# Four quadrants of 375 keys each instead of 384, 384, 384 and 348, by loading nine rows of each third again

## What was changed

From step 2 on (EVEN = 2), each quadrant gets 375 keys. In each third and batch, nine rows (the last of the four in partitions 29 to 31 of quadrants 0, 1 and 2) are loaded once more into the partitions 125 to 127, in three places each, over the rows that landed there. This takes six small transfers of nine rows of 2 KB each step; each waits until the 1 MB load of its third and batch has landed, and all six have to land before the first transpose of the step. Scores are then taken over 3x125 contiguous columns in each quadrant; the nine places in each quadrant that are left out are set once to a very low value, by a memset in step 1 that waits for the copies of the transposed probabilities. Transposes of the probabilities, their copies and the attention work on 128 partitions instead of 125.

```diff
--- before.py
+++ after.py
@@ -17,6 +17,7 @@
 RING = 4
 AHEAD = 11
 EARLY = 6
+EVEN = 2
 LOW = -1e30
 
 
@@ -36,7 +37,9 @@
     MAIN = Q // 16 * 16
     REST = Q - (QUADS - 1) * QUAD
     GAPS = QUAD - REST
-    assert Q * KT_N == S and KPG == C and 96 < Q < 128 and T <= HALF and STEPS % 2 == 0 and 6 <= AHEAD <= SLOTS < J
+
+    COLS = GK // QUADS
+    assert Q * KT_N == S and KPG == C and GAPS == QUADS - 1 < KPG and COLS == KPG * QUAD - GAPS and T <= HALF and STEPS % 2 == 0 and 6 <= AHEAD <= SLOTS < J
 
     x_v = x.rearrange("(n b) t d -> n b t d", b=2)
     out_v = out.rearrange("(n b) t d -> n b t d", b=2)
@@ -54,6 +57,8 @@
 
         def sem(name):
             return stack.enter_context(nc.semaphore(name))
+
+
 
 
         keys = [sb(f"keys{i}", [128, GROUPS, 2, KPG, D]) for i in range(2)]
@@ -146,7 +151,8 @@
         b_loaded = sem("b_loaded")
         sign_loaded = sem("sign_loaded")
         first_loaded = [sem(f"first_loaded{g}") for g in range(GROUPS)]
-        keys_loaded = [sem(f"keys_loaded{i}") for i in range(2)]
+        keys_loaded = [[sem(f"keys_loaded{i}_{g}") for g in range(GROUPS)] for i in range(2)]
+        keys_moved = [sem(f"keys_moved{i}") for i in range(2)]
         x_norm_loaded = sem("x_norm_loaded")
         x_res_loaded = sem("x_res_loaded")
         out_stored = sem("out_stored")
@@ -259,16 +265,26 @@
                     at = p * (2 * S) + (b * S + g * GK)
                     if is_last(p) and b == 1 and g == GROUPS - 1:
                         src = ctx_rows[at:at + GK, :].rearrange("(q k) d -> q (k d)", k=KPG)
-                        sp.dma_start(dst[0:MAIN], src[0:MAIN]).then_inc(keys_loaded[par], 16)
-                        sp.dma_start(dst[MAIN:Q], src[MAIN:Q]).then_inc(keys_loaded[par], 16)
+                        sp.dma_start(dst[0:MAIN], src[0:MAIN]).then_inc(keys_loaded[par][g], 16)
+                        sp.dma_start(dst[MAIN:Q], src[MAIN:Q]).then_inc(keys_loaded[par][g], 16)
                     else:
                         src = ctx_rows[bass.ds(at, 128 * KPG), :].rearrange("(q k) d -> q (k d)", k=KPG)
-                        sp.dma_start(dst, src).then_inc(loaded or keys_loaded[par], 16)
+                        sp.dma_start(dst, src).then_inc(loaded or keys_loaded[par][g], 16)
 
             def load_x(p, dst, loaded):
                 src = x_v[bass.ds(p, 1)].rearrange("n b t d -> (n b) t d")
                 for b in range(2):
                     sp.dma_start(dst[b * HALF:b * HALF + T, :], src[b]).then_inc(loaded, 16)
+
+            def move_keys(p, g):
+                par = p % 2
+
+                sp.wait_ge(keys_loaded[par][g], (p // 2 + par) * 32 + (16 if is_last(p) and g == GROUPS - 1 else 0))
+                for b in range(2):
+                    at = p * (2 * S) + b * S + g * GK
+                    rows = ctx_rows[at:at + GK, :].rearrange("(q k) d -> q k d", k=KPG)[REST:REST + GAPS * QUAD, KPG - 1, :]
+                    sp.dma_start(keys[par][Q:128, g, b, 0:GAPS, :],
+                                 rows.rearrange("(i m) d -> i m d", m=QUAD)[:, 0:GAPS, :]).then_inc(keys_moved[par], 16)
 
             def store(p):
                 dst = out_v[bass.ds(p, 1)].rearrange("n b t d -> (n b) t d")
@@ -298,11 +314,16 @@
                 load_x(u, x_norm, x_norm_loaded)
 
             def step(p, par, half):
+                if not (is_first(p) or is_last(p, 0)) and p + 1 >= EVEN:
+                    move_keys(p + 1, 0)
                 if not is_first(p):
                     sp.wait_ge(x1_ready, p)
                     load_x(p, x_res, x_res_loaded)
                 if p < 3:
                     next_x(2 * p + 2)
+                if not (is_first(p) or is_last(p, 0)) and p + 1 >= EVEN:
+                    move_keys(p + 1, 1)
+                    move_keys(p + 1, 2)
                 if not is_first(p):
                     sp.wait_ge(result_ready, p)
                     store(p - 1)
@@ -426,8 +447,8 @@
                 act.wait_ge(probsT_full, p * GROUPS + g + 1)
                 if is_first(p):
                     act.wait_ge(signs_split, C)
-                copy(probsT[0:Q, KPG * g:KPG * (g + 1), :],
-                     bank[0:Q, 0:KPG * R].rearrange("q (k r) -> q k r", r=R)).then_inc(probsT_copied, 1)
+                copy(probsT[:, KPG * g:KPG * (g + 1), :],
+                     bank.rearrange("q (k r) -> q k r", k=KPG)[:, :, 0:R]).then_inc(probsT_copied, 1)
 
             def y_to_quadrants(p):
                 act.wait_ge(x1n_turned_ready, p + 1)
@@ -510,7 +531,11 @@
             def turns(p, par, half, js):
 
                 if js[0] == 0:
-                    dve.wait_ge(keys_loaded[par], half * 96 + par * 96 + (16 if is_last(p) else 0))
+                    if p >= EVEN:
+                        dve.wait_ge(keys_moved[par], (p - EVEN) // 2 * 96 + 96)
+                    else:
+                        for g in range(GROUPS):
+                            dve.wait_ge(keys_loaded[par][g], 32)
                 for j in js:
                     turn(p, par, half, j)
 
@@ -744,6 +769,12 @@
                 if not first:
                     finish(p - 1, 1 - par)
                 row_sums(p)
+                if p == EVEN - 1:
+
+                    dve.wait_ge(probsT_copied, (p + 1) * GROUPS)
+                    nc.vector.memset(
+                        scores[:, :, 0:KT_N * QUAD].rearrange("p i (g c) -> p i g c", g=GROUPS)[:, :, :, COLS:KPG * QUAD],
+                        LOW).then_inc(psum_set, 1)
                 if first:
                     turns(*nxt, (0, 1, 2, 3))
                 elif not last:
@@ -828,8 +859,9 @@
                     bank = (bank_b[:, :], scores[:, 0, :], scores[:, 1, :])[g]
 
                     pe.wait_ge(exp_ready, p * GROUPS + (1 if g == 0 else GROUPS))
+
                     for k in range(KPG):
-                        mm = pe.transpose(bank[0:Q, k * R:(k + 1) * R], probs[0:R, KPG * g + k, 0:Q], ident[0:R, 0:R])
+                        mm = pe.transpose(bank[:, k * 128:k * 128 + R], probs[0:R, KPG * g + k, :], ident[0:R, 0:R])
                     mm.then_inc(probsT_full, 1)
 
             def attend(p, par):
@@ -844,8 +876,8 @@
                         pe.wait_ge(result_ready, p)
                     for k in range(KPG * g, KPG * (g + 1)):
                         for b in range(2):
-                            mm = pe.matmul(attended[b * HALF:b * HALF + T, :], probsT[0:Q, k, b * HALF:b * HALF + T],
-                                           keys[par][0:Q, g, b, k - KPG * g, :], start=(k == 0), stop=(k == KT_N - 1))
+                            mm = pe.matmul(attended[b * HALF:b * HALF + T, :], probsT[:, k, b * HALF:b * HALF + T],
+                                           keys[par][:, g, b, k - KPG * g, :], start=(k == 0), stop=(k == KT_N - 1))
                     mm.then_inc(attended_group, 1)
 
             def score(p):
@@ -855,22 +887,29 @@
                     pe.wait_ge(q_spread_act, p * 10)
                 if not is_first(p):
                     pe.wait_ge(exp_ready, p * GROUPS)
+                if p == EVEN:
+                    pe.wait_ge(psum_set, 2)
                 for j in range(J):
                     if is_first(p) and j % QUADS == 0:
                         pe.wait_ge(first_q_spread_act, 8 * (j // QUADS) + 8)
                         pe.wait_ge(first_q_spread_dve, 2 * (j // QUADS) + 2)
                     pe.wait_ge(turned_ready, p * J + j + 1)
                     for i in range(QUADS):
-                        n = REST if i == QUADS - 1 else QUAD
                         rows = slice(QUAD * i, QUAD * (i + 1))
-                        columns = scores[:, i, 0:KT_N * QUAD].rearrange("p (g k c) -> p g k c", g=GROUPS, c=QUAD)
                         for b in range(2):
                             if j % QUADS == i:
                                 q = queries_of[rows, place(p), j // QUADS, b, :]
                             else:
                                 q = qT[rows, (j - i) % QUADS - 1, j // QUADS, b, :]
-                            mm = pe.matmul(columns[b * HALF:b * HALF + T, :, :, 0:n], q,
-                                           turned[rows, j % SLOTS, :, b, :, 0:n], start=(j == 0), stop=(j == J - 1))
+                            columns = scores[b * HALF:b * HALF + T, i, 0:KT_N * QUAD]
+                            if p >= EVEN:
+                                columns = columns.rearrange("p (g c) -> p g c", g=GROUPS)[:, :, 0:COLS]
+                                k_rows = turned[rows, j % SLOTS, :, b, :, :].rearrange("p g k c -> p g (k c)")[:, :, 0:COLS]
+                            else:
+                                n = REST if i == QUADS - 1 else QUAD
+                                columns = columns.rearrange("p (g k c) -> p g k c", g=GROUPS, c=QUAD)[:, :, :, 0:n]
+                                k_rows = turned[rows, j % SLOTS, :, b, :, 0:n]
+                            mm = pe.matmul(columns, q, k_rows, start=(j == 0), stop=(j == J - 1))
```

## What the kernel has to compute

```python
# x: (32, 56, 512), ctx: (32, 1500, 512), float32
def layer(x, ctx, Wq, bq, Wk, bk, sign, scale):
    xn = layernorm(x)
    Q = xn @ Wq.T + bq
    K = ctx @ Wk.T + bk
    attn = softmax(Q @ K.T / sqrt(512))       # over the 1500 keys
    x = x + attn @ ctx                        # the raw ctx rows are the values
    return x + (layernorm(x) @ sign) * softplus(scale)
```

## Where the time went without the edit

| what | before |
|---|---|
| median of 3 runs | 496.21 us (495.55 to 497.02) |
| the profiled execution | 495.8 us, span 494.2 us |
| busy: TensorE / VectorE / ScalarE | 484.1 us (98%) / 387.6 us (78%) / 303.4 us (61%) |
| chain that ended last | PE 81%, DMA 8%, DVE 6%, ACT 2% |
| the two largest lines of that chain | attention (L847) 31%, scores (L872) 28% |
| DMA, whole span | 115.65 MB, mean 234 GB/s |
| start of the issue of the last store | 491.9 us |

### Profiler output for the unedited kernel

The page is one execution under the profiler, slowest core; times in us unless marked ns, Lnnn a source line. Parts: engine busy times, 40 slices in busy tenths (PEclk is TensorE's granted clock), DMA queues, the critical chain, the costliest instruction groups (busy, mean ns, idle before and its releaser), DMA issues.

```text
span 494.2 us, 13365 instructions
## 1 busy us (share of the span) xinstructions
PE 484.1 (98%) x5690; PEld 275.4 (56%) x5690; DVE 387.6 (78%) x624; ACT 303.4 (61%) x796; POOL 32.1 (7%) x92
## 2 busy tenths in 40 slices
PE   7999999999999999999999999999999999999997
PEld 4565464574736556473645647474655647364545
DVE  2798989879888969888896978888797777778623
ACT  3295668556684966667595766668486626456420
POOL 1100010101001010000101000000100000000000
PEclk9999999999999999999999999999999999999999
DMA  8996855918567391937649193855819284680000
GB/s 280 419 378 277 326 234 188 383 45 336 213 246 324 131 417 61 377 155 295 273 154 409 53 411 131 319 230 202 367 53 423 94 341 190 255 294 20 21 19 19
DMA packets 22336, 115.65 MB, mean 234 GB/s; under 512 B 3481, under 2 KB 3705, under 8 KB 9993
## 3 DMA queue, kind: packets, MB, share of 16 engines
q1 hardware_dynamic: 21776, 114.75, 59.8%
q10 hardware_dynamic: 502, 0.06, 0.1%
HBM read 111.13 MB, written 3.67 MB: 232 GB/s over the span
## 4 chain that ended last, share of the span: by engine, by line
PE 81%; DMA 8%; DVE 6%; ACT 2%; SPq 1%; issue 1%; DVEq 0%
PE attended L847 31%; PE scores L872 28%; PE bank_c L811 8%; DMA keys<-in_ctx 5%; DVE turned L505 3%; PE scores L832 2%; PE bank_a L882 2%; PE bank_a L881 2%; PE bank_a L885 2%; PE scores L902 2%; DMA x_norm<-in_x 2%; DMA keys<-in_L_xattn_Wq 2%; ACT probs L419 1%; DVE gmax L586 1%; PE bank_b L832 1%
## 5 line engine op out<-in xcount | busy, mean ns | idle before, releaser
L505 DVE STREAM_TRANSPOSE turned<-keys 128x768 f32<-128x768 f32 x244 | 219.4, 947 | 3.3 <-DMA keys<-in_ctx 2.3
L872 PE MATMUL scores<-turned,qT 32*56 32x384 f32 (+1 forms) x3072 | 171.0, 478 | 0.8 <-DVE turned L505 0.7
L847 PE MATMUL attended<-keys,probsT 125*56 125x512 f32 x768 | 168.2, 594 | 0.9 <-ACT probsT L378 0.9
L872 PE MATMUL scores<-turned,queries_of 32*56 32x384 f32 (+1 forms) x1024 | 162.2, 478 | 0.0
L378 ACT ACTIVATE probs<-probs 32x128 f32<-32x128 f32 (+1 forms) x240 | 72.1, 300 | 75.5 <-DVE probs L626 70.0
L872 PEld LDWEIGHTS scores<-turned,qT 32*56 32x56 f32 x3072 | 90.2, 124 | 50.3 <-issue 20.6
L847 PEld LDWEIGHTS attended<-keys,probsT 125*56 125x56 f32 x768 | 52.5, 130 | 104.4 <-issue 102.8
L378 ACT ACTIVATE qT<-queries_of 32x448 f32<-32x448 f32 (+2 forms) x182 | 95.6, 525 | 8.5 <-DVE queries_of L578 2.3
L872 PEld LDWEIGHTS scores<-turned,queries_of 32*56 32x56 f32 x1024 | 63.0, 124 | 26.3 <-issue 18.2
L419 ACT ACTIVATE probs<-scores,ebias 120x512 f32<-120x512 f32 x48 | 32.5, 685 | 52.1 <-DVE ebias L593 52.1
L378 ACT ACTIVATE xnT<-xn_turned 32x128 f32<-32x128 f32 (+1 forms) x192 | 56.4, 294 | 8.1 <-DVE xn_turned L548 3.6
(11 more groups left out here) (120 smaller groups left out, 339.7 us busy)
## 6 DMA issues: line engine op xcount, KB each, us to landing
keys<-in_ctx SPq DMA_DIRECT2D x95, 1024.0 KB, 8.6
x_norm<-in_x SPq DMA_DIRECT2D x32, 112.0 KB
x_res<-in_x SPq DMA_DIRECT2D x32, 112.0 KB
out<-x1n SPq DMA_DIRECT2D x30, 112.0 KB
keys<-in_ctx SPq DMA_DIRECT2D x1, 896.0 KB
keys<-in_L_xattn_Wk SPq DMA_DIRECT2D x1, 768.0 KB, 6.6
keys<-in_L_xattn_Wq SPq DMA_DIRECT2D x1, 768.0 KB, 8.5
probsT<-in_L_ffn_sign SPq DMA_DIRECT2D x2, 256.0 KB, 20.4
```

The lines of the kernel that those rows point to most:

```text
L505: nc.vector.transpose(turned[:, j % SLOTS, :, :, :, :].rearrange("p g b k c -> p (g b k) c"), keys[par][:, :, :, :, QUAD * j:QUAD * (j + 1 ...
L847: mm = pe.matmul(attended[b * HALF:b * HALF + T, :], probsT[0:Q, k, b * HALF:b * HALF + T], keys[par][0:Q, g, b, k - KPG * g, :], start=(k ...
L872: mm = pe.matmul(columns[b * HALF:b * HALF + T, :, :, 0:n], q, turned[rows, j % SLOTS, :, b, :, 0:n], start=(j == 0), stop=(j == J - 1))
```

## Expected

The prediction took TensorE, busy for 98% of the span, to bound the kernel. A gain of 3.0 us in the later steps and a loss of about 2.2 us gave near 495.3 us, in a range of 492.8 to 497.0.

## On the chip

The kernel needs nearly the same time, 0.37% more.

The changed kernel takes 497.69 us (median of 22 runs), the kernel before in the same runs 496.07 us: a ratio of 1.0037, with a 95% interval of 1.0026 to 1.0047. It is slower, by 0.37%; the forecast of 495.3 us and its range up to 497.0 us are both missed.

The account below looks back on a forecast made before the run.

Parts of the forecast that it names:

- The widest quadrant sets the pace: Scores on TensorE: three wide quadrants set the pace, so 9 columns less save 0.24 us a step, 3.4 us in fourteen.
- The moves queue behind x_norm in step 1: SyncE's queue, step 1: four moves behind x_norm land near 76.7 us, not 72.95; some 2.2 us reach step 2's scores.
- The later steps pay: From step 3 on, moves come right behind the keys and cost nothing; shorter scores gain 3.0 us in the later steps.
- The other side that the prediction named: Early wait hidden by earlier landing or slack; the whole 3.4 us count: 492.9 us; chance 0.36 of over 0.3% faster.

## Review

### Why the prediction was wrong

The main cause of the slowdown: in steps 1 and 2 SyncE issues four of the six small transfers of moved keys behind an x_norm load, which itself waits for VectorE; VectorE then waits about 5 and 2.5 us (4.67 and 2.43 us in the first profile) for the moved rows before it can turn the keys, in just the steps in which it has no slack. TensorE's next scores wait for the turned keys, and the softmax after them waits longer still. With these four transfers put ahead of x_norm, and nothing else changed, the kernel took 493.82 us, 0.9962 of the time before (0.9946 to 0.9977), where the change as made takes 1.0037 (1.0026 to 1.0047).

**The widest quadrant sets the pace: right.** The prediction took 9 columns less in the three wide quadrants for 0.24 us a step. The scores of an ordinary step went from 10.49 to 10.27 us, although the sum of columns stayed at 1,500. With the 375 columns and no moves (nine rows of each third left out) the kernel took 492.97 us against 496.09 us, a gain of 3.1 us by the medians and of 2.7 us by the ratio of 0.9945 (1.8 to 3.7); the prediction had 3.4 us for it in fourteen steps. The Trainium skill, "TensorE: Matmul & The Clock Gate", section "The mechanism" of its Part 3, says that matmuls in different row groups overlap, so that a pack lasts about as long as one of them; the trace agrees, 0.22 us being saved where 64 records in a row are 9 columns shorter (64 x 9 columns at 2.4 GHz are 0.24 us).

**The moves queue behind x_norm in step 1: the right mechanism, too small a price.** This is the step that failed. The prediction let the moved rows land near 76.7 us and took the 2.2 us that reach the scores of step 2 for the whole loss. That part was nearly right: VectorE's last transpose for these scores started at 95.96 us before, at 98.26 us with the moves alone and at 98.80 us in the second profile of the changed kernel, 2.3 and 2.8 us later. But the delay grew behind the scores: the maximum over them, with which the softmax begins, came 3.5 and 4.1 us later. With the moves alone, scores as before, the kernel took 499.33 us against 496.09 us, 3.2 us more, and 3.06 us of them had been lost after the attention of step 3. Three things were missed; no run gives the share of each:

- The landing was taken as 2 us, from the kernel's last store. The last of the four small transfers took 3.41 us from the start of its issue until it released VectorE. With the four put ahead of x_norm it took 2.3 us; there only two of them were issued together, and no x_norm load stood ahead of them. The Trainium skill, "DMA: Bandwidth & Descriptors", section "Anatomy of one DMA — SWDGE (gpsimd) path", gives about 2.0 us of fixed cost for a transfer issued by GpSimd, whatever its size; these were issued by SyncE, behind others, and took longer, and the measurement decides.
- The same happens once more in step 2: there too the moves of two thirds stand behind an x_norm load, and VectorE waited another 2.43 us (2.42 us with the moves alone). The prediction spoke of step 1 only and let the moves come right behind the keys after it.
- What VectorE loses does not only delay its last transposes. Its turn of x1 comes late too, ScalarE's 16 copies follow that, and VectorE's next maximum over the scores waits for them. VectorE's timeline at the end of the scores of step 2, before and in the second profile of the changed kernel:

```profile
96.92 0.62 DVE L631 TENSOR_TENSOR x1nT_low<-probs,x1nT_high 128x480 fp32r<-128x480 f32 x1
97.99 1.76 DVE L586 TENSOR_REDUCE gmax<-scores 120x4 f32<-120x1536 f32 x1 [0.45 <-PE scores L872]
```

```profile
98.80 0.98 DVE L526 STREAM_TRANSPOSE turned<-keys 128x768 f32<-128x768 f32 x1
...
101.48 0.66 DVE L656 TENSOR_TENSOR x1nT_low<-probs,x1nT_high 128x480 fp32r<-128x480 f32 x1 [1.65 <-ACT x1nT_high L399]
102.06 1.75 DVE L611 TENSOR_REDUCE gmax<-scores 120x4 f32<-120x1536 f32 x1
```

Before, the maximum waited for TensorE's scores; now VectorE waits 1.65 us for the copies and gets to the maximum behind them. In step 3 the chain of the first profile runs through just these copies:

```profile
127.51 0.72 DVE probs L651
...
128.26 0.31 ACT probs L399
...
133.46 0.61 ACT x1nT_high L399
...
134.10 0.66 DVE x1nT_low L656
134.76 1.68 DVE gmax L611
```

**The later steps pay: yes, but less than was counted.** The prediction had 3.0 us for them. With the change from step 4 on, twelve steps gained 2.3 us by the medians (493.76 and 496.09 us) and 1.7 us by the ratio of 0.9965 (1.0 to 2.5 us); twelve times the 0.22 us of one step would be 2.6 us. Whether the later moves cost anything is not shown: from the residual after step 3 to the last one the kernel before took 337.85 us (485.25 less 147.40), the changed one 335.45 and 336.88 us in two profiles, which is 2.4 and 1.0 us less, the 375 columns without moves 2.2 us less, the moves alone 0.78 us more, and the change from step 4 on, with all its moves, 3.4 us less. In ordinary steps VectorE's waits for the moved rows, 0.3 to 1.8 us, go into the time that it used to wait for the attention (2.32 us). In step 14 the wait was 3.4 to 5.0 us, against 0.88 us before. With the moves alone that step, from residual to residual, was 1.0 us longer than before (28.63 and 27.63 us), which is more than those 0.78 us; in the changed kernel it was not longer (27.38 and 27.41 us).

**The sum.** The prediction took 3.0 us of gain less 2.2 us of loss, 0.8 us faster; 1.6 us slower was measured. The change from step 4 on gained 2.3 us, from step 2 on it lost 1.6 us, so that the moves in steps 1 and 2 cost 3.9 us by the medians (3.6 us by the ratios) where the prediction had 2.2 us. Of the 2.4 us that the forecast was off, the loss makes 1.7 us and the gain 0.7 us. The two parts by themselves agree with this: the columns gave 0.55% and the moves cost 0.72%, together a ratio near 1.002, and 1.0037 was measured; the intervals of the two parts (0.19% either way each) cover the difference. A part of it would follow from the scores of steps 2 and 3: they wait for the turned keys, so their shorter columns bring nothing there. This was argued and not measured.

**The other side that the prediction named, an early wait that stays hidden, would nearly have come with another order.** It named 492.9 us. With the four transfers ahead of x_norm the kernel took 493.82 us; with the moves from step 4 on, behind no x_norm load, the residual after step 3 stood where it stood before (147.40 us in both), and the kernel took 493.76 us, a ratio of 0.9965 (0.995 to 0.998).

### What to carry to other kernels

A small transfer that others wait for has to be priced by its place in its queue first, and by its size last: look at what the transfer ahead of it waits for, in the first steps above all, where the order is often another than in the steady state. Before a new wait is laid on an engine that is not the bottleneck, look for the steps in which that engine shows no idle time; the mean busy share (78% here) does not tell them. Where concurrent row groups have unequal lengths, levelling them is worth the difference between the longest and the mean (here 9 columns of 384, 0.22 us a step), if the data can be rearranged off the path.

### What was not expected of the hardware

The last of four small transfers, each of nine rows of 2 KB (18 KB) to three partitions, landed 3.41 us after the start of its issue, with nothing under way but the two x_norm loads of 112 KB issued just ahead of the four (the 0.30 MB of the view below are these six). This view of the DMA engines of the changed kernel from 74.2 to 78.7 us, in 40 slices, shows the mean busy share of the 16 engines in tenths and GB/s, which stay below 100 from the twelfth slice on.

```profile
DMA  0493397468512111141202220010000000000000
GB/s 0 91 200 109 127 401 255 109 237 328 200 37 55 36 73 55 55 91 18 55 18 36 36 36 0 18 18 0 0 0 0 0 0 0 0 0 0 0 0 0
```

The last bytes move in slice 27, near 77.2 us (slices of 0.11 us); VectorE was released at 78.64 us, 1.4 us later. From the twelfth slice to there the busy share is mostly 0.1 to 0.2, as much as two or three of the 16 engines would make (an estimate from this row): the small rows trickled in while most engines had nothing to do. A spread of these rows over more partitions was not tried.

TensorE's pause of 1.23 and 0.74 us in step 0 of one profile, with nothing to wait for in the records, did not come again in a second profile of the same kernel; one profile of a kernel can be off by a microsecond in a place that the change does not touch.
